# Squares of the attention output by bank, their sums on VectorE, and three places for block outputs

## The edit

ScalarE squares all tiles of a bank in one instruction, without its accumulator; VectorE adds up the squares by tile in three new reductions, which have slots of their own between `mix` and `norm0`, and GpSimd waits for those (`s_sum`). `rows_out` gets a third place, so that the first store of a group waits for the group three before.

```diff
--- before.py
+++ after.py
@@ -41,7 +41,7 @@
 
 RING = 6
 VALUES = 4
-OUT_BUFS = 2
+OUT_BUFS = 3
 X1_RING, XF_RING, BACK_RING, YG_RING, OUT_RING = 8, 2, 3, 16, 4
 
 
@@ -57,8 +57,9 @@
             "q_ch1": 42.25, "square0": 46.75, "square1": 48.5, "square2": 49, "exp": 76.5}
 DVE_SLOT = {"bn1_0": 4.75, "bn1_1": 5.75, "stats1": 5.75, "inverse": 11.5, "gx": 24.25, "k_part": 24, "q_max": 26.75,
             "q_shift": 28, "k_max": 29, "k_shift": 31.5, "q_sum": 36, "q_norm": 36.75, "ctx": 39.75, "mix": 45.5,
-            "norm0": 54, "norm1": 55, "norm2": 56, "x1": 58, "bn2_0": 59.5, "bn2_1": 60.75, "stats2": 62.25,
-            "logits": 67, "scores": 72.25, "xf0": 77.75, "xf1": 79.25, "pick": 83, "place": 87.5, "table": 89}
+            "sum0": 48.25, "sum1": 49.75, "sum2": 50.5, "norm0": 54, "norm1": 55, "norm2": 56, "x1": 58,
+            "bn2_0": 59.5, "bn2_1": 60.75, "stats2": 62.25, "logits": 67, "scores": 72.25, "xf0": 77.75,
+            "xf1": 79.25, "pick": 83, "place": 87.5, "table": 89}
 POOL_SLOT = {"r1": 8.25, "rms": 51, "r2": 64.25, "send": 91}
 SEND_STEP = FETCH_STEP = 1.25
 
@@ -276,7 +277,7 @@
         s_m_mm, s_mix = sem("mix_product"), sem("mix_done")
         s_q_tr, s_q_ch = sem("q_transposed"), sem("q_ch_done")
 
-        s_fin, s_ss = sem("attention_out"), sem("square_sum")
+        s_fin, s_ss, s_sum = sem("attention_out"), sem("squared"), sem("square_sum")
         s_rms, s_y, s_x1 = sem("rms_step"), sem("normed_out"), sem("x1_done")
         s_st2, s_r2, s_xf = sem("stats2_step"), sem("r2_done"), sem("xf_done")
         s_gate, s_gate_exp = sem("gate_step"), sem("gate_exp")
@@ -463,7 +464,7 @@
                     pool.tensor_tensor(r1[:, :], st1[:, 4, :], minus_half[:, :], ALU.pow).then_inc(s_r1, 1)
                 if g == at(n, POOL_SLOT["rms"]):
                     wait(pool, s_y, n * 3)
-                    pool.wait_ge(s_ss, (n + 1) * TILES)
+                    pool.wait_ge(s_sum, (n + 1) * 3)
                     pool.tensor_tensor(ss[:, 1, :], ss[:, 0, :], rms_eps[:, :], ALU.add).then_inc(s_rms, 1)
                     pool.wait_ge(s_rms, n * 2 + 1)
                     pool.tensor_tensor(r_rms[:, :], ss[:, 1, :], minus_half[:, :], ALU.pow).then_inc(s_rms, 1)
@@ -558,9 +559,9 @@
                     if h == 0:
                         wait(act, s_rms, n * 2)
                     act.wait_ge(s_fin, n * 3 + h + 1)
-                    for k, t in enumerate(F_TILES[h]):
-                        act.activation(square[:, t, :], ab[:, BANK_OF[f"F{h}"], k * WIDE:k * WIDE + P], ACT.Square,
-                                       accum_out=ss[:, 0, t:t + 1]).then_inc(s_ss, 1)
+                    first, count = F_TILES[h][0], len(F_TILES[h])
+                    bank = ab[:, BANK_OF[f"F{h}"], 0:count * WIDE].rearrange("p (t c) -> p t c", c=WIDE)
+                    act.activation(square[:, first:first + count, :], bank[:, :, 0:P], ACT.Square).then_inc(s_ss, 1)
                 if g == at(n, ACT_SLOT["exp"]):
                     act.wait_ge(s_gate, n * GATE + 2)
                     act.activation(gate[:, 2, :, :], gate[:, 1, :, :], ACT.Exp).then_inc(s_gate_exp, 1)
@@ -742,6 +743,11 @@
                     dve.tensor_tensor(mix[:, n % 2, :], ab[:, BANK_OF["M"], 0:WIDE], b_out_bc[:, :],
                                       ALU.add).then_inc(s_mix, 1)
 
+                for h in [h for h in range(3) if g == at(n, DVE_SLOT[f"sum{h}"])]:
+                    first, count = F_TILES[h][0], len(F_TILES[h])
+                    dve.wait_ge(s_ss, n * 3 + h + 1)
+                    dve.tensor_reduce(ss[:, 0, first:first + count], square[:, first:first + count, :], X_AXIS,
+                                      ALU.add).then_inc(s_sum, 1)
                 for h in [h for h in range(3) if g == at(n, DVE_SLOT[f"norm{h}"])]:
                     tiles, count = F_TILES[h], len(F_TILES[h])
                     if h == 0:
```

## What the kernel has to compute

```python
# x: (16, 128, 32, 32) f32, i.e. 16 images of 128 channels and 1024 tokens; 8 experts
def rmsnorm(x, g):                                   # over the channels
    inv = rsqrt(sum(x * x, axis=1, keepdims=True) + 1e-12)
    return x * inv * (g * 128 ** 0.5)
xn = rmsnorm(layernorm_over_channels(x), g_norm)
q, k, v = einsum('bchw,oc->bohw', xn, W_qkv)         # 4 heads of 32
q = softmax(q, over head_dim); k = softmax(k, over tokens)
context = einsum('bhdn,bhen->bhde', k, v)
out = einsum('bhde,bhdn->bhen', context, q) * 32 ** -0.5
out = einsum('bchw,oc->bohw', out, W_out) + b_out
x = x + rmsnorm(out, g_out)                          # its sum of squares is what the change touches
t = tokens(x); xf = layernorm(t)
cw = top-2 of softmax(xf @ gate_w + gate_b)          # weights of two experts a token
t = t + sum over e of cw[:, e] * (gelu(xf @ W1[e] + b1[e]) @ W2[e] + b2[e])
```

## Where the time went without the edit

| | before |
|---|---|
| median of 3 runs | 1190.2 us |
| profiled execution | 1178.34 us, span 1176.6 us, granted clock 0.794 |
| PE busy | 716.4 us (61%) |
| DVE busy | 536.5 us (46%), 1839 instructions |
| ACT busy | 516.6 us (44%), 1382 instructions |
| POOL busy | 594.2 us (51%), 602 instructions |
| DMA | 173.44 MB, mean 147 GB/s |

### Its profile

The page is one execution under the profiler, slowest core; times in us unless marked ns, Lnnn a source line. Parts: engine busy times, 40 slices in busy tenths (PEclk is TensorE's granted clock), DMA queues, the critical chain, the costliest instruction groups (busy, mean ns, idle before and its releaser), DMA issues.

```text
span 1176.6 us, 15264 instructions
## 1 busy us (share of the span) xinstructions
PE 716.4 (61%) x3979; PEld 593.5 (50%) x3979; DVE 536.5 (46%) x1839; ACT 516.6 (44%) x1382; POOL 594.2 (51%) x602
## 2 busy tenths in 40 slices
PE   4654386894766748495676677385675643571921
PEld 2443266673655547473655565374555532461820
DVE  3578546662754436363654455362554322020211
ACT  2332265662736436362646454272645332240642
POOL 1136743447273745746274756546274747345055
PEclk9777788996887869787787878697688867695965
DMA  7102444764464547445374556455364635482722
GB/s 182 59 16 66 143 138 149 223 190 141 133 207 125 174 124 228 125 152 169 116 216 128 173 153 188 119 164 171 103 188 134 195 117 157 120 244 76 236 89 65
DMA packets 120862, 173.44 MB, mean 147 GB/s; under 512 B 20792, under 2 KB 82888, under 8 KB 120776
## 3 DMA queue, kind: packets, MB, share of 16 engines
q1 hardware_dynamic: 103352, 138.65, 38.8%
q0 software_dynamic: 16384, 33.59, 9.4%
q10 hardware_dynamic: 1040, 0.21, 0.2%
HBM read 112.86 MB, written 62.14 MB: 149 GB/s over the span
## 4 chain that ended last, share of the span: by engine, by line
PE 27%; another core or an unknown queue 24%; DVE 16%; issue 15%; ACT 7%; POOL 6%; DMA 2%; SPq 2%; POOLq 0%; DVEq 0%; ACTq 0%
PE y_ps L1058 7%; PE h_ps L1048 6%; PE ab L981 4%; PE ab L993 3%; PE ab L968 2%; POOL y_rows L498 2%; ACT hid L594 2%; PE t_ps L1039 2%; POOL rows_in L484 2%; DMA xb<-rows_in 2%; DVE yb L932 1%; PE ab L1015 1%; DVE bn L687 1%; ACT y_rows L581 1%
## 5 line engine op out<-in xcount | busy, mean ns | idle before, releaser
L484 POOL DMA_INDIRECT rows_in<-xf_tok,row_of x256 | 259.1, 1012 | 310.5 <-issue 217.0
L1058 PE MATMUL y_ps<-wb,hid 128*128 128x128 f32 x1472 | 233.4, 309 | 251.0 <-DVE yb L932 122.6
L1058 PEld LDWEIGHTS y_ps<-wb,hid 128*128 128x128 f32 x1472 | 215.6, 220 | 286.8 <-issue 187.4
L498 POOL DMA_INDIRECT y_rows<-rows_out,row_back x256 | 246.6, 963 | 151.9 <-issue 77.1
L932 DVE TENSOR_TENSOR yb<-y_ps,wb 128x256 f32<-128x256 f32 x184 | 77.5, 421 | 378.8 <-remote 269.5
L594 ACT ACTIVATE hid<-h_ps,wb 128x256 f32<-128x256 f32 x368 | 159.3, 480 | 136.8 <-remote 62.9
L1048 PE MATMUL h_ps<-xt,wb 128*128 128x256 f32 x736 | 214.0, 418 | 0.5 <-issue 0.5
L588 ACT ACTIVATE xt<-t_ps 128x256 f32<-128x256 f32 x184 | 71.2, 387 | 250.9 <-remote 156.1
L1048 PEld LDWEIGHTS h_ps<-xt,wb 128*128 128x128 f32 x736 | 144.8, 215 | 23.7 <-issue 3.5
L539 ACT ACTIVATE qkv<-ab,r 128x392 f32<-128x392 f32 x128 | 74.0, 591 | 143.3 <-remote 58.1
L981 PE MATMUL ab<-wqkv_t,x_sb 128*128 128x392 f32 x256 | 110.5, 549 | 16.6 <-DVE gate_f L756 14.3
(11 more groups left out here) (165 smaller groups left out, 931.6 us busy)
## 6 DMA issues: line engine op xcount, KB each, us to landing
wb<-experts SPq DMA_DIRECT2D x184, 321.0 KB
xb<-rows_in SPq DMA_DIRECT2D x184, 128.0 KB
rows_out<-yb SPq DMA_DIRECT2D x184, 128.0 KB
rows_in<-zeros SPq DMA_DIRECT2D x78, 128.0 KB, 2.2
x_sb<-in_x_dram SPq DMA_DIRECT2D x16, 512.0 KB
out_dram<-out_sb SPq DMA_DIRECT2D x32, 256.0 KB
rows_in<-xf_tok,row_of POOLq DMA_INDIRECT x256
y_rows<-rows_out,row_back POOLq DMA_INDIRECT x256
```

What stands on the lines that cost most here:

```text
L484: pool.indirect_dma_start(out=rows_in[group_of(n) % 2], out_offset=bass.IndirectOffsetOnAxis(ap=row_of[:, n % X1_RING, k, t:t + 1], axis=0 ...
L498: pool.indirect_dma_start(out=y_rows[:, r, k, :], out_offset=None, in_=rows_out[p % OUT_BUFS][0:BLOCKS[p] * ROWS, :], in_offset=bass.Indir ...
L1058: last = pe.matmul(y_ps[:, i * P:(i + 1) * P], hid[:, q % 2, k, i * P:(i + 1) * P], wb[:, r, HIDDEN + k * CH:HIDDEN + (k + 1) * CH], start ...
```

## Timing with the edit

New time over old: 1.0222, so slower.

The changed kernel took 1206.24 us, the median of 10 runs (1195.53 to 1222.62), against 1181.06 us for the kernel before in 10 runs, the three known ahead of the prediction among them: a ratio of 1.0222, 95% interval 1.0174 to 1.0271. The forecast was 1183 us, between 1163 and 1204 us.

A forecast was written before the change was run, and what follows sets the result against it. The prediction took no engine as the limit (PE, the busiest, 61% of the span), with bursts between stretches in which queues do not run. Gains of 3 + 4 + 5 less 5 made 7 us off 1190: 1183 us, between 1163 and 1204.

The forecast's parts named there:

- instructions of ScalarE: ScalarE's squares: three an image instead of eight with accumulator reads, 22 us instead of 63.5 us, so ScalarE loses 41 us.
- VectorE's sums: Three new sums an image on VectorE, about 0.55, 0.55 and 0.42 us: 1.5 us an image, 24 us in all.
- removing SyncE's five waits for added rows: Third place for block outputs removes 22.2 us of SyncE's waits; a quarter counted, 5 us gained, as loads are issued ahead.
- a freer ScalarE lets gelu and the weighting of rows come sooner: Within bursts, gelu and row weighting come sooner and 208 fewer instructions pass ScalarE's queue: 4 us gained.
- a gain of 0.2 us an image at the squares: On the path after an image's last product, squares and sums get slightly shorter: 16 x 0.2 = 3 us gained.
- VectorE's added work: VectorE's extra work, in order with the block outputs on which PE waits 122.6 us, gives back some 5 us.
- The strongest way to the other side: Bursts wait for VectorE: its 24 us of sums count whole, ScalarE's saving does not, 1209 us; slower had 0.30.

## Afterwards

### Why the prediction was wrong

- That instructions of ScalarE would cost 22 us instead of 63.5 us, and VectorE's sums 24 us, was right: 22.2 and 23.3 us were measured, with 545 and 409 ns for the sums and 502 and 384 ns for the squares.
- That removing SyncE's five waits for added rows (22.2 us) would give 5 us back was not borne out: with the third place alone the kernel took 1178.41 against 1185.83 us, a ratio of 0.998 (0.9905 to 1.0055), and with three buffers but the old wait put back the changed kernel still took 1210.12 us. Alone it neither helps measurably nor harms.
- The step that failed is the term "a freer ScalarE lets gelu and the weighting of rows come sooner, 4 us gained", together with adding up each engine's change as if the engines' relative order did not matter. With ScalarE's saving alone, three squares and no sums, the kernel took 1184.33 against 1185.83 us, 1.0013 (0.9949 to 1.0077): no gain shows. In the changed kernel GpSimd was let forward instead. In the seventh of the first ten images with fetches it had waited 3.00 us for the statistics of stage 2; now they were there in time, and its 16 fetches began 28.8 us after the row numbers instead of 31.8, ahead of the moment at which VectorE shifts q. During fetches the other engines get little done (PE, DVE and ACT are all idle in 165 of 320 us): q was shifted 48.9 us after the row numbers instead of 33.6, and GpSimd stood idle for 20.76 us behind the fetches instead of 10.30. That it was ScalarE's relief that brought the statistics forward is likely and not shown.
- The main cause of the loss is that race between GpSimd's fetches and VectorE's attention work. The ten stretches with fetches and attention side by side, each from one image's row numbers to the next image's, took together 664.2 us before and 688.8 us after the change, 24.6 of the 28.0 us by which the profiled span grew; in five of them k was shifted within 8 us of the first fetch before, in one after. One added wait of GpSimd for the shifted q, on one chip, took the changed kernel from 1204.79 to 1174.49 us, below the 1187.7 us of the kernel before, with the same squares, sums and places, and its ten stretches to 665.6 us. The kernel before went to 1170.55 us with the same wait, its ten stretches to 665.5 us. So the difference between the two kernels fell from 17.1 to 3.9 us by the medians, from 18.0 to 7.4 by the means. The 30 us that the changed kernel gained are well clear of the scatter of the runs; that the difference between the kernels shrank is at the edge of it.
- A second, smaller cause lies ahead of the fetches, where the prediction had counted on a gain of 0.2 us an image at the squares. VectorE has the sums in its list behind the work on the row tables, and in the third image GpSimd got them 8.7 us after the second image's row numbers, where it had ScalarE's after 4.4 us. In eleven traces the fifth image's row numbers come at 249.8 to 252.3 us with the sums and at 241.7 to 246.2 us without. The means differ by 7.6 us, more than the 5 us that the prediction gave VectorE's added work in all. In the two traces compared above it is 3.6 us.
- The strongest way to the other side was put down as "VectorE's 24 us of sums lie on the path whole, 1209 us". The number came close to the 1206.24 us measured; the reason holds only for the first five images. With the sums on VectorE and all eight squares still on ScalarE the kernel took 1193.58 against 1185.83 us, 1.0043 (0.9945 to 1.014). Squares and sums together, with two places, took 1.0058 and then 1.0223 on another chip. Neither half alone shows a loss beyond its interval; both kernels scatter by 2% and more on one chip.
- The page did show where to look: 24% of the chain waited for nothing the profile names, and GpSimd's sends waited 92 us for row numbers, in six places. Neither was followed to the stretch it lay in.

Left open: why hand-offs are slow during fetches; how the lost races divide between ScalarE's relief and VectorE's sums in the stretches that were not followed one by one (in three of the four that turned the fetches began only 0.8 to 1.1 us sooner); and whether the third place, which alone costs nothing, adds to the loss of the squares: with squares, sums and two places the ten stretches took 664.6 and 666.8 us in the two traces there are, no longer than before.

### What to carry to other kernels

Where engines run fixed lists in parallel, look for pairs of instructions with the same slot and no wait between them; when one of them starts a stretch that slows everyone else, time taken off any engine can move it to the wrong side. Before counting a saving on an engine that is not the limit, ask whose wait it ends and what that engine then starts. A deliberate wait on the engine that runs ahead can be worth more than the saving: here one wait brought the changed kernel 30 us, where the change that took 41 us off ScalarE had cost 25. And when work moves to another engine, look at what stands ahead of it in that engine's list.

### What the runs showed of the hardware

Hand-offs between engines are much slower while GpSimd issues indirect fetches. Inside such a stretch of the changed kernel (instructions in order of time):

```profile
486.59 1.03 PE L1054 MATMUL h_ps<-xt,wb 128*128 128x256 f32 x4
...
493.79 0.39 ACT L589 ACTIVATE xt<-t_ps 128x256 f32<-128x256 f32 x1 [5.88 <-remote]
...
494.77 1.92 PE L1054 MATMUL h_ps<-xt,wb 128*128 128x256 f32 x4
...
498.00 0.00 SPq L374 DMA_DIRECT2D wb<-experts  x1
498.64 0.95 POOL L499 DMA_INDIRECT y_rows<-rows_out,row_back  x1 [0.30 <-issue]
499.89 0.94 POOL L499 DMA_INDIRECT y_rows<-rows_out,row_back  x1 [0.30 <-issue]
500.89 0.84 ACT L595 ACTIVATE hid<-h_ps,wb 128x256 f32<-128x256 f32 x2 [6.71 <-remote]
```

Counted by blocks, the gelu at 500.89 reads the products that ended at 487.62, and ScalarE's instruction before it in its list ended at 494.18: 6.71 us of idle time with its input there. From 496.69 to 500.89 only GpSimd's fetches run, and one load that SyncE issues. The products of 494.77 are read only by the gelu at 508.28. Over the run the median from the end of a block's first products to its own gelu is 11 us for the 30 blocks whose products end within fetches and 0.04 us for the 103 that end where GpSimd issues nothing; in the kernel before it is 11 us (32 blocks) and 0.2 us (93). Waits of ScalarE's own list are in these numbers too. The sends, which use the same kind of instruction in the other direction, are milder: all of PE, DVE and ACT are idle in 42 of 327 us of sends, and in 165 of 320 us of fetches.

It is not a slowing of VectorE's instructions. The Trainium skill, GPSIMD Engine Reference, section Key points, says that GpSimd shares its SBUF interfaces with VectorE and contends with VectorE instructions that have two SBUF inputs. The traces show next to nothing of that here: the shift of q, with two such inputs, takes 1214 to 1234 ns in all 16 images of the kernel before, and the one at 544.35 us runs beside a fetch in 1.22 us; in the changed kernel 15 take at most 1227 ns and one, beside a fetch, 1286 ns. TensorE and ScalarE stand idle as well.
